# A graph network kernel with seven lots of sorted messages in place of five, clearing on ScalarE's queue, and two steps of VectorE moved to TensorE and ScalarE

## The chip, the core and the metric

The kernel runs on one core of one Trainium2 chip, as one program. The metric is the device time in microseconds from start to end. The engines are TensorE (PE), VectorE (DVE), ScalarE (ACT), GpSimd (POOL) and SyncE (SP); each runs its own instructions in the order in which they are written and waits on semaphores for the others. SP, ACT and POOL also issue transfers (DMA), each on a queue of its own; the core has 16 DMA engines.

## The reference

3125 nodes with 128 features, 53125 edges sorted by `dst`. Two layers, each with a residual; the first multiplies by edge weights and sums, the second is a softmax over the edges that end at a node, feature by feature, with an MLP behind it.

```python
h = jnp.maximum(_layernorm(x, axis=-1), 0.0)
# first layer: side[r] = sum over edges with src == r of edge_weight * h[dst]
gathered = vals[:, None] * x[cols]            # vals = edge_weight, cols = dst
side = jax.ops.segment_sum(gathered, rows, num_segments=n)      # rows = src
light_out = (emb + N_LAYERS * side) / (N_LAYERS + 1)            # 0.25 h + 0.75 side
x = x + light_out
h = jnp.maximum(_layernorm(x, axis=-1), 0.0)
# second layer
m = node_feats[src] + edge_feats
ex = jnp.exp(m - segment_max(m, dst)[dst])
agg = segment_sum(m * ex / segment_sum(ex, dst)[dst], dst)
x = x + relu(agg @ mlp_w.T + mlp_b) * scale + node_feats
```

## The kernel before

**Tiles.** Nodes stand in 25 blocks of 125 on the partitions (`xs`, `hs`); seven chunks of up to four blocks (`CHUNKS`) are what the norm works on. Edges stand in 104 groups of 512, four to a partition (`LANES`). The core works in three stages.

**Start.** SP loads x by chunks. VectorE takes mean and variance, ScalarE the root and the normalised h, GpSimd the last block of each chunk (`norm_last`). SP writes h to HBM as `h_table`, 112 partitions and then the other 13 of each chunk (L504). VectorE works out from `src` which of the 25 blocks an edge's row belongs to (`block_g`), the numbers of batches and blocks (`block_col`, `lot_col`), and the place of every message in a table sorted by block (`count_blocks`, `find_places`, `keep_places`), helped by small products of TensorE: `spread_blocks` (L896), `sum_base` (L906), `sum_places` (L916), and the turning of lists (`turn_list`, L889).

**First layer, 104 steps.** The groups are taken in the order `ORDER`, class by class: 13 classes of eight groups, every 13th group forming a class. In step n SP loads a window of 64 rows of `h_table` (`hwin`, L535; up to eight ahead), VectorE marks which row of the window each edge reads (`mark_near`, L1266), TensorE multiplies (L989, result in `ps_b`), ScalarE weighs the result into one of eight slots of `msg` (L759), and GpSimd scatters the 512 messages to their places in HBM in four indirect transfers (`sorted_table`, L674). ScalarE takes a slot again when its scatter of eight steps before has landed.

Classes form lots, given as (classes, partitions, rows a partition, least count). A block has partitions x rows places in a lot. When all of a lot's messages have landed, its blocks are loaded back to a ring of six slots of up to eight rows (`load_unit`, L522; what fits a slot is a unit), VectorE compares each row's node number with the 125 nodes of the block (`pick_unit`, L1244), TensorE sums the rows with that as its weights (`sum_unit`, L938: as many products for a block as the lot has rows; each is two matmul instructions in the trace), and VectorE adds the sums to `xs` (`add_side`, L1257). `SPANS` gives the steps in which a lot's units run. The places beyond a lot's least count have to be zero, so they are cleared first from a tile of zeros (`clear_lot`, L494) on SP's queue: lot 0 at the start, lots 1 to 4 at SP's steps 2, 12, 16 and 20. In step 6 VectorE adds 0.25 h to xs in one instruction (L1306), in step 10 it zeroes the 6378 columns `acc_t` of the second layer's sums (L1310). The last lot's units run after the last step, with every other comparison on GpSimd (L685). Then comes the second norm, and `h2_table` is written.

**Second layer.** For each group GpSimd gathers rows of `h2_table` (L695, four indirect transfers), and the other engines do the softmax in running form and the sums; behind it stand the MLP and the output. The branch `out_of_windows` isn't taken.

The order on each engine is the order of the text below; the numbers that shift work between steps are `SPANS`, `AHEAD` (4, how many steps ahead of its sums a unit is loaded) and `CLEAR_STEPS`.

## Time and profile before

| | us |
|---|---|
| median of 3 runs (lowest, highest) | 1181.49 (1180.3, 1184.05) |
| profiled execution | 1183.9 |
| its span, first to last instruction | 1182.1 |
| first scatter begins | 32.24 |
| last scatter begins | 573.59 |
| first gather begins | 616.55 |
| busy: PE, DVE, ACT, POOL | 925.1, 730.5, 565.3, 838.6 |

The span is what the rows are measured in; some 2 us lie around it. A matmul's busy time is modelled, so 925.1 us of TensorE do not mean that it is the limit. For that the chain of waits and the idle times of each engine are read, stage by stage.

### The profile page before, as it was taken

What the parts mean: (1) busy time and instruction counts of PE and PEld (TensorE: products, weight loads), DVE (VectorE), ACT (ScalarE), POOL (GpSimd) and SP (SyncE); (2) the same over time, 40 slices, a digit from 0 to 9 for tenths busy, and PEclk for the clock granted to TensorE, in tenths of its full rate; (3) what the DMA queues carried; (4) which work ended last, traced back from release to release, by engine and by line L of the source; (5) the groups of instructions that cost most, each with busy time, mean ns of one, the idle gap of its engine ahead of it and who ended that gap; (6) DMA issues with size and microseconds to landing.
All of it is one profiled execution on the core that took longest, in us unless ns stands there. A gap on an engine that the chain in (4) does not pass through costs nothing.

```text
span 1182.1 us, 19309 instructions
## 1 busy us (share of the span) xinstructions
PE 925.1 (78%) x5311; PEld 760.2 (64%) x5311; DVE 730.5 (62%) x1109; ACT 565.3 (48%) x1760; POOL 838.6 (71%) x902
## 2 busy tenths in 40 slices
PE   2576999975899995997736778777787877788885
PEld 1454876653788884887734666666666666667664
DVE  7263544422365553466465777788777877777884
ACT  3222233222122222121044777777777777778874
POOL 5487777777777777777447777777777777777741
PEclk9999955555587876699876999999999999998988
DMA  7798531111665625568433333333333433333312
GB/s 197 177 203 210 171 92 62 61 63 59 175 162 136 182 78 150 152 195 237 138 97 77 105 102 107 105 107 104 107 106 105 107 106 104 104 103 102 90 36 56
DMA packets 83738, 142.70 MB, mean 121 GB/s; under 512 B 18941, under 2 KB 44067, under 8 KB 83671
## 3 DMA queue, kind: packets, MB, share of 16 engines
q1 hardware_dynamic: 56231, 85.78, 27.9%
q0 software_dynamic: 26624, 55.43, 16.0%
q10 hardware_dynamic: 816, 0.70, 0.2%
q8 instruction: 29, 0.48, 0.2%
q14 instruction: 38, 0.31, 0.1%
HBM read 95.38 MB, written 46.46 MB: 120 GB/s over the span
## 4 chain that ended last, share of the span: by engine, by line
POOL 46%; PE 26%; issue 17%; DMA 5%; DVE 3%; ACT 2%; SPq 0%; ACTq 0%; POOLq 0%; DVEq 0%
POOL msg L695 32%; POOL sorted_table L674 13%; PE ps_sum L938 12%; PE ps_b L989 7%; DMA ring<-sorted_table 3%; PE ps_cap L916 2%; PE ps_mt L945 2%; DMA sorted_table<-msg,place_t 1%; ACT hs L723 1%; POOL bank L685 1%; PE ps_sum L1040 1%; DVE bank L1266 1%; DVE bank L1244 1%; DMA xs<-in_x_dram 0%; DMA msg<-h_table,rows 0%
## 5 line engine op out<-in xcount | busy, mean ns | idle before, releaser
L674 POOL DMA_INDIRECT sorted_table<-msg,place_t x416 | 407.5, 980 | 147.8 <-issue 122.6
L695 POOL DMA_INDIRECT msg<-h_table,rows x416 | 396.3, 953 | 138.1 <-issue 125.9
L759 ACT ACTIVATE msg<-ps_b,w_t 128x128 f32<-128x128 f32 x416 | 118.4, 367 | 269.9 <-PE ps_b L989 269.9
L1040 PEld LDWEIGHTS ps_sum<-bank 128*128 128x128 f32 x1664 | 208.1, 196 | 55.9 <-issue 51.4
L938 PE MATMUL ps_sum<-ring,bank 112*125 112x128 f32 (+2 forms) x1150 | 181.1, 326 | 53.9 <-DVE bank L1244 35.3
L989 PE MATMUL ps_b<-hwin,bank 64*128 64x128 f32 x832 | 181.4, 383 | 45.5 <-DVE bank L1266 17.1
L938 PEld LDWEIGHTS ps_sum<-ring,bank 112*125 112x125 f32 (+2 forms) x1150 | 170.8, 235 | 62.3 <-issue 49.1
L1040 PE MATMUL ps_sum<-bank 128*128 128x64 f32 x1664 | 202.4, 276 | 1.6 <-DVE bank L1405 1.6
L1266 DVE TENSOR_SCALAR bank<-ps_mt,part_col 64x512 f32<-64x512 f32 x104 | 77.2, 742 | 202.2 <-PE ps_mt L945 202.2
L989 PEld LDWEIGHTS ps_b<-hwin,bank 64*128 64x128 f32 x832 | 154.9, 276 | 68.1 <-DVE bank L1266 32.0
L1398 DVE TENSOR_TENSOR_SCAN bank<-ps_cap,bank 128x511 f32<-128x511 f32 x104 | 133.1, 1280 | 3.7
L1421 DVE TENSOR_TENSOR m<-m,msg 128x512 f32<-128x512 f32 x104 | 72.4, 696 | 100.6 <-DMA msg<-h_table,rows 100.6
L1394 DVE TENSOR_TENSOR_SCAN bank<-ps_cap,bank 128x512 f32<-128x512 f32 x104 | 132.6, 1275 | 2.0 <-ACT bank L775 1.6
L1018 PE MATMUL ps_cap<-cap_g,identb 104*128 104x512 bf16 x104 | 42.3, 407 | 100.4 <-DVE bank L1398 100.4
L1244 DVE TENSOR_TENSOR bank<-ps_mt,ring 112x875 f32<-112x875 f32 (+4 forms) x74 | 82.0, 1117 | 62.6 <-DMA ring<-sorted_table 43.4
L1028 PE MATMUL ps_b<-m,minus 128*128 128x512 f32 x208 | 114.3, 633 | 0.0
L782 ACT ACTIVATE far<-iota_w,rel_minus 128x64 f32<-128x64 f32 x416 | 110.6, 341 | 0.0
L775 ACT COPY bank<-ps_mt 128x512 f32<-128x512 f32 x104 | 61.0, 587 | 63.3 <-PE ps_mt L1050 63.2
L1018 PEld LDWEIGHTS ps_cap<-cap_g,identb 104*128 (+1 forms) x104 | 10.2, 98 | 122.1 <-issue 101.5
L1050 PE MATMUL ps_mt<-ident,m 128*128 128x128 f32 x416 | 65.5, 282 | 18.0 <-DVE m L1421 18.0
L753 ACT COPY msg<-low_t 128x4 f32<-128x4 f32 x104 | 21.6, 208 | 112.2 <-DMA sorted_table<-msg,place_t 112.2
L1405 DVE TENSOR_TENSOR bank<-m,ps_b 128x512 f32<-128x512 f32 x104 | 69.2, 666 | 8.9 <-ACT ps_b L822 8.5
(153 smaller groups left out, 1027.4 us busy)
## 6 DMA issues: line engine op xcount, KB each, us to landing
m<-in_edge_attr_dram SPq DMA_DIRECT2D x103, 256.0 KB
ring<-sorted_table SPq DMA_DIRECT2D x25, 495.0 KB
ring<-sorted_table SPq DMA_DIRECT2D x25, 404.2 KB
sorted_table<-msg,place_t POOLq DMA_INDIRECT x416
msg<-h_table,rows POOLq DMA_INDIRECT x416
ring<-sorted_table SPq DMA_DIRECT2D x12, 470.2 KB
ring<-sorted_table SPq DMA_DIRECT2D x12, 462.0 KB
sorted_table<-m SPq DMA_DIRECT2D x1, 3712.5 KB, 23.1
```

Of the source, the lines that this page charges most:

```text
L674: nc.gpsimd.indirect_dma_start(sorted_table[:, :], bass.IndirectOffsetOnAxis(ap=place_t[:, n, j:j + 1], axis=0), msg[:, s, j, :], None).th ...
L695: nc.gpsimd.indirect_dma_start(gathered[:, g % LANDING, j, :], None, h2_table[:, :], bass.IndirectOffsetOnAxis(ap=rows[:, g, j:j + 1], axi ...
L759: copied = nc.scalar.activation(msg[:, s, j, 0:D], ps_b[:, b, j, :], ACT.Copy, scale=w_t[:, g, j:j + 1])
L782: nc.scalar.activation(far[:, j, :], iota_w[:, :], ACT.Abs, bias=rel_minus[:, bass.ds(g, 1), j:j + 1].rearrange("p a j -> p (a j)")) \
L938: mm = pe.matmul(ps_sum[0:NP_, k % 2, at:at + D], picks[0:of, t, i * wide + r, :], ring[0:of, u % RING, i * wide + r, 0:D], start=(r == 0) ...
L989: mm = pe.matmul(ps_b[:, b, j, :], here[:, b, j, :], hwin[:, s, :], start=True, stop=True)
L1028: pe.matmul(ps_b[:, b, :, :].rearrange("p j c -> p (j c)"), minus[:, :], m[:, (k - 2) % SLOTS, :, :].rearrange("p j c -> p (j c)"), start= ...
L1040: mm = pe.matmul(ps_sum[:, b, q * WINDOW:(q + 1) * WINDOW], ec[:, b, q, j, :], oh[:, b, j, :], start=(j == 0), stop=(j == LANES - 1))
L1244: nc.vector.tensor_tensor(picks[0:of, u % PICKS, 0:wide, :], nodes[0:of, :].rearrange("p (a n) -> p a n", a=1) .to_broadcast([of, wide, NP_]),
L1266: nc.vector.tensor_scalar(here[:, n % 2, :, :], ps_mt[0:WINDOW, 0, :].rearrange("p (e j) -> p j e", j=LANES), part_col[0:WINDOW, 0:1], Non ...
L1394: nc.vector.tensor_tensor_scan(now, ps_cap[:, 0, :], mt[:, b, :], before, ALU.min, ALU.max).then_inc(scan_done, 1)
L1398: nc.vector.tensor_tensor_scan(back, ps_cap[:, 0, GROUP - 1:0:-1], back, mx[:, c, GROUP - 1:GROUP], ALU.min, ALU.max) \
```

## The change

The five lots become seven, of 1, 2, 3, 3, 2, 1 and 1 classes, with rows 2, 4, 5, 5, 4, 2, 2; 97 units take the place of 77, and 25 x 24 = 600 products of sums that of 575. The clearings go to ScalarE's queue: lot 0 behind its loads of lists, the others behind its steps 2, 8, 12, 16, 20 and 24. The short part of h (13 partitions) is written by GpSimd between its pieces of the norm, the other part still by SP. 0.25 h is added by TensorE: a tile `quarter` with 0.25 on its diagonal multiplies h of a block into the sums of lot 0 (25 products more), while 0.75 moves into the weights `w_t`. ScalarE zeroes `acc_t` in eight parts in steps 32 to 39. VectorE adds a lot's sums before it compares the next units. At the start VectorE works out the block numbers behind the statistics of the first chunk and `near_g` behind `base_row`; TensorE spreads the blocks first, and `sum_base` comes before the turning of `low_f`. The first eight loads of edge features go from SP's steps 24 to 31 to 40 to 47. Some semaphores are merged.

```diff
-LOTS = ((1, 114, 2, 100), (5, 120, 8, 672), (4, 112, 7, 528), (2, 112, 4, 224), (1, 114, 2, 100))
+LOTS = ((1, 114, 2, 100), (2, 112, 4, 224), (3, 120, 5, 376), (3, 120, 5, 376), (2, 112, 4, 224), (1, 114, 2, 100),
+        (1, 114, 2, 100))
+ZERO_CUTS = 8
...
-    SPANS = ((16, 24), (56, 84), (88, 108), (108, 114))
+    SPANS = ((16, 28), (32, 52), (56, 78), (80, 96), (96, 107), (107, 111))
...
-            CLEAR_STEPS = (2, 12, 16, 20)
...
-                        sp.wait_ge(h_written, 32 * NCH)
+                        sp.wait_ge(h_written, 16 * NCH)
+                        sp.wait_ge(short_written, 16 * NCH)
...
+            def write_short(c, ch):
+
+                pool.wait_ge(h_done, ch[-1] - c)
+                pool.wait_ge(h_last, c + 1)
+                nc.gpsimd.dma_start(blocks(h_table[0:N, :])[WIDE:NP_, ch[0]:ch[-1] + 1, :],
+                                    hs[WIDE:NP_, ch[0]:ch[-1] + 1, :]).then_inc(short_written, 16)
+
             for c, ch in enumerate(CHUNKS):
                 norm_last(c, ch, shift_done, h_raw, h_last)
+                if c >= 1:
+                    write_short(c - 1, CHUNKS[c - 1])
+            write_short(NCH - 1, CHUNKS[-1])
...
+            CLEAR_STEPS = (2, 8, 12, 16, 20, 24)
+
+            def clear_lot(q):
+                act.dma_start(spare_places(q), zeros[0:CLEARERS, 0:CLEAR_ROWS[q] * ROW]
+                             .rearrange("p (a c) -> p a c", a=1).to_broadcast([CLEARERS, NBLK, CLEAR_ROWS[q] * ROW])) \
+                  .then_inc(cleared[q], 16)
+
+            act.wait_ge(zeroed, 1)
+            clear_lot(0)
             normalize(0, h_done, 1)
...
+                if n in CLEAR_STEPS:
+                    clear_lot(1 + CLEAR_STEPS.index(n))
+                if n in range(32, 32 + ZERO_CUTS):
+                    n0, n1 = COLS * (n - 32) // ZERO_CUTS, COLS * (n - 31) // ZERO_CUTS
+                    nc.scalar.copy(acc_t[:, :, n0:n1], zero_col[:, 0:1].rearrange("p (a c) -> p a c", a=1)
+                                   .to_broadcast([P, 2, n1 - n0])).then_inc(acc_zero, 1)
...
+                    if q == 0:
+                        pe.matmul(ps_sum[0:NP_, k % 2, at:at + D], quarter[0:NP_, 0:NP_], hs[:, a, :],
+                                  start=True, stop=False)
...
-                if n == 6:
-
-                    dve.wait_ge(h_done, NBLK - NCH)
-                    dve.wait_ge(h_last, NCH)
-                    nc.vector.scalar_tensor_tensor(out=xs[0:NP_, :, :], in0=hs[:, :, :], scalar=0.25,
-                                                   in1=xs[0:NP_, :, :], op0=ALU.mult, op1=ALU.add).then_inc(xh_done, 1)
-                    dve.wait_ge(xh_done, 1)
                 if n == 10:
-                    nc.vector.memset(acc_t[:, :, :], 0.0).then_inc(acc_zero, 1)
...
```

SP's queue at the beginning of the 104 steps, before: `h_table<-hs` is the last write of h, each `hwin` a step's window, `sorted_table<-m` a clearing.

```order
L504 DMA h_table<-hs 13x128
L531 TENSOR_LOAD base_row
L531 ISA x2
L535 ISA
L535 DMA hwin<-h_table 64x128
L531 TENSOR_LOAD base_row
L531 ISA x2
L535 ISA
L535 DMA hwin<-h_table 64x128
```

```order
L535 DMA hwin<-h_table 64x128
L494 DMA sorted_table<-m 32x25x1188
L531 TENSOR_LOAD base_row
L531 ISA x2
L535 ISA
L535 DMA hwin<-h_table 64x128
```

The second piece is steps 2 and 3. ScalarE's instructions of steps 2 and 3 after the change:

```order
L770 ACTIVATE msg<-ps_b,w_t 128x128 x4
L743 DMA sorted_table<-m 32x25x924
L761 COPY msg<-zero_col 128x4x3
L764 COPY msg<-low_t 128x4
L770 ACTIVATE msg<-ps_b,w_t 128x128 x4
```

The clearing of lot 1 has left its place between the windows of steps 2 and 3 on SP and stands between the messages of these steps on ScalarE.

VectorE in steps 5 to 10, before; L1266 marks the rows of a step's window, L1306 adds 0.25 h, L1310 zeroes the sums:

```order
L1231 TENSOR_SCALAR place_t<-ps_cap 128x16
L1306 SCALAR_TENSOR_TENSOR xs<-hs,xs 125x3200
L1266 TENSOR_SCALAR bank<-ps_mt,part_col 64x512 x2
L1205 TENSOR_SCALAR ps_cap<-ps_cap,block_col 100x512
L1207 SCALAR_TENSOR_TENSOR bank<-ps_cap,zero_col 100x512
L1266 TENSOR_SCALAR bank<-ps_mt,part_col 64x512
L1214 TENSOR_TENSOR base<-ps_cap,lot_col 100x1
L1220 TENSOR_TENSOR tally<-tally,bank 100x1
L1225 SCALAR_TENSOR_TENSOR bank<-bank,base,ps_cap 100x512
L1266 TENSOR_SCALAR bank<-ps_mt,part_col 64x512
L1231 TENSOR_SCALAR place_t<-ps_cap 128x16
L1310 MEMSET bank 128x6378
```

The same place after the change:

```order
L1260 TENSOR_SCALAR place_t<-ps_cap 128x16
L1295 TENSOR_SCALAR bank<-ps_mt,part_col 64x512 x2
L1234 TENSOR_SCALAR ps_cap<-ps_cap,block_col 100x512
L1236 SCALAR_TENSOR_TENSOR bank<-ps_cap,zero_col 100x512
L1295 TENSOR_SCALAR bank<-ps_mt,part_col 64x512
L1243 TENSOR_TENSOR base<-ps_cap,lot_col 100x1
L1249 TENSOR_TENSOR tally<-tally,bank 100x1
L1254 SCALAR_TENSOR_TENSOR bank<-bank,base,ps_cap 100x512
L1295 TENSOR_SCALAR bank<-ps_mt,part_col 64x512
L1260 TENSOR_SCALAR place_t<-ps_cap 128x16
L1333 TENSOR_SCALAR minus<-ident 128x128
L1334 TENSOR_SCALAR quarter<-ident 128x128
```

The two long instructions are gone from VectorE; `quarter` has come.

TensorE from its first instructions to the first product of step 0, before:

```order
L945 MATMUL ps_mt<-near_g,identb 64x512
L896 MATMUL ps_cap<-block_g,batches 100x512
L889 MATMUL ps_sum<-ident,w_g 128x104 x4
L889 MATMUL ps_sum<-ident,low_f 128x104 x4
L906 MATMUL ps_cap<-bank,later 100x1
L916 MATMUL ps_cap<-batch_of,bank 128x4 x4
L896 MATMUL ps_cap<-block_g,batches 100x512
L989 MATMUL ps_b<-hwin,bank 128x128 x4
```

and after:

```order
L914 MATMUL ps_cap<-block_g,batches 100x512
L970 MATMUL ps_mt<-near_g,identb 64x512
L907 MATMUL ps_sum<-ident,w_g 128x104 x4
L924 MATMUL ps_cap<-bank,later 100x1
L907 MATMUL ps_sum<-ident,low_f 128x104 x4
L934 MATMUL ps_cap<-batch_of,bank 128x4 x4
L914 MATMUL ps_cap<-block_g,batches 100x512
L1014 MATMUL ps_b<-hwin,bank 128x128 x4
```

The blocks are spread before the window's marks, and `sum_base` (L906, then L924) stands ahead of the turning of `low_f`.

## Rows read from the trace of the kernel before

**Rows 1.** Chain that ended last, from the page: shares of the span by engine.

```profile
POOL 46%; PE 26%; issue 17%; DMA 5%; DVE 3%; ACT 2%; SPq 0%; ACTq 0%; POOLq 0%; DVEq 0%
```

**Rows 2.** Timeline of POOL: start, duration (us), instruction, count, [idle before <- releaser].

```profile
9.59 0.44 POOL L659 TENSOR_SCALAR hs<-xs,rstd,shift 125x128 f32<-125x128 f32 x1
10.12 0.55 POOL L662 TENSOR_SCALAR hs<-hs 125x128 f32<-125x128 f32 x1
...
32.24 1.22 POOL L674 DMA_INDIRECT sorted_table<-msg,place_t  x1 [13.05 <-ACT msg L759]
...
55.85 0.96 POOL L674 DMA_INDIRECT sorted_table<-msg,place_t  x1 [8.51 <-ACT msg L759]
...
64.68 4.06 POOL L674 DMA_INDIRECT sorted_table<-msg,place_t  x1 [0.30 <-issue]
...
81.67 6.38 POOL L674 DMA_INDIRECT sorted_table<-msg,place_t  x1 [0.30 <-issue]
88.36 0.95 POOL L674 DMA_INDIRECT sorted_table<-msg,place_t  x1 [0.30 <-issue]
```

**Rows 3.** Timeline of SP's queue: issues of windows and of a clearing.

```profile
25.30 3.02 SPq L535 DMA_DIRECT2D hwin<-h_table  x3
28.36 0.58 SPq L494 DMA_DIRECT2D sorted_table<-m  x1
```

**Rows 4.** Timeline of PE: the products of steps 0 and 3.

```profile
28.69 2.07 PE L989 MATMUL ps_b<-hwin,bank 64*128 64x128 f32 x8
...
52.36 2.04 PE L989 MATMUL ps_b<-hwin,bank 64*128 64x128 f32 x8 [12.41 <-issue]
```

**Rows 5.** DMA issues (KB, us to landing); then tile h_table from 0 to 40 us.

```profile
sorted_table<-m SPq DMA_DIRECT2D x1, 3712.5 KB, 23.1
...
L504 SPq DMA_DIRECT2D h_table<-hs x14: 317/508/2470, 10.8 to 22.7; - x14
...
DMA to landing us min/median/max: 2.1/4.2/15.7
```

**Rows 6.** Timeline of DVE: the start, and the two long instructions.

```profile
20.23 0.13 DVE L1188 TENSOR_SCALAR block_col<-part_col 128x1 f32<-128x1 f32 x1
...
21.40 0.76 DVE L1205 TENSOR_SCALAR ps_cap<-ps_cap,block_col 100x512 f32<-100x512 f32 x1
...
25.23 0.16 DVE L1214 TENSOR_TENSOR base<-ps_cap,lot_col 100x1 f32<-100x1 f32 x1 [1.23 <-PE ps_cap L906]
...
64.42 3.49 DVE L1306 SCALAR_TENSOR_TENSOR xs<-hs,xs 125x3200 f32<-125x3200 f32 x1
...
81.78 5.37 DVE L1310 MEMSET bank<- 128x6378 f32 x1 [1.28 <-issue]
```

**Rows 7.** Timeline of POOL around the tail of the first layer.

```profile
573.59 0.95 POOL L674 DMA_INDIRECT sorted_table<-msg,place_t  x1 [0.30 <-issue]
...
600.29 4.62 POOL L685 TENSOR_SCALAR bank<-iota_n,ring 114x125 f32<-114x125 f32 x8 [3.06 <-DMA ring<-sorted_table]
616.55 1.84 POOL L695 DMA_INDIRECT msg<-h_table,rows  x1 [11.64 <-DMA h_table<-hs]
```

**Rows 8.** DMA queues (q1 SP, q0 scatters) from 64:68, 60:80, 60:100 us.

```profile
q1 hardware_dynamic: 186, 0.79, 97.1%
...
q0 software_dynamic: 246, 0.51, 7.7%
...
q1 hardware_dynamic: 2472, 6.89, 82.6%
q0 software_dynamic: 757, 1.58, 11.9%
```

**Rows 9.** Chain of waits in order of time: sum_places of steps 90 and 98.

```profile
471.41 1.96 PE ps_cap L916 x8
...
516.58 1.96 PE ps_cap L916 x8
```

**Rows 10.** Busy time (count) of PE, PEld, DVE, ACT, POOL; PEclk, DMA share, GB/s.

```profile
578.00:598.00 20.00, 13.60 (x115) 12.92 (x113) 12.24 (x30) 2.24 (x6) 9.27 (x16) 0.98 0.41 140
```

More of the change, by code:

```diff
@@ L217, in gnn_kernel @@
         minus = sb("minus", [P, P])
+        quarter = sb("quarter", [P, P])
         tally = sb("tally", [BN, len(LOTS)])
@@ L502, in _ @@
                 sp.wait_ge(h_last, c + 1)
-                for p0, p1 in PARTS:
-                    sp.dma_start(blocks(h_table[0:N, :])[p0:p1, ch[0]:ch[-1] + 1, :],
-                                 hs[p0:p1, ch[0]:ch[-1] + 1, :]).then_inc(h_written, 16)
+                sp.dma_start(blocks(h_table[0:N, :])[0:WIDE, ch[0]:ch[-1] + 1, :],
+                             hs[0:WIDE, ch[0]:ch[-1] + 1, :]).then_inc(h_written, 16)
             def load_group(slot, rows):
@@ L614, in _ @@
         def _(pool):
+            nc.gpsimd.iota(part_col[:, :], pattern=[[1, 1]], base=0, channel_multiplier=1,
+                           allow_small_or_imprecise_dtypes=True).then_inc(part_told, 1)
             nc.gpsimd.memset(prev_g[:, :], -1).then_inc(lists_set, 1)
@@ L946, in spread_near @@
                           start=True, stop=True).then_inc(near_spread, 1)
+            pe.wait_ge(marks_made, 5 + 2 * BATCH)
+            pe.wait_ge(blocks_told, 3)
+            pe.wait_ge(base_ready, 1)
+            spread_blocks(0)
             pe.wait_ge(near_done, 1)
             spread_near(0)
-            pe.wait_ge(marks_made, 5 + 2 * BATCH)
-            pe.wait_ge(blocks_told, 3)
-            spread_blocks(0)
             pe.wait_ge(lists_loaded, 16 * 9)
             turn_list(w_g, ps_sum[:, 0, :])
+            sum_base(0)
             pe.wait_ge(low_done, 1)
             turn_list(low_f, ps_sum[:, 1, :])
-            pe.wait_ge(base_ready, 1)
-            sum_base(0)
             sum_places(0)
@@ L1330, in _ @@
                       .then_inc(reach_done, 1)
-                for u in units_at(n + 1):
-                    pick_unit(u)
                 for q in range(LAST):
@@ L1336, in _ @@
                             add_side(q, c)
+                for u in units_at(n + 1):
+                    pick_unit(u)
                 if n == G:
```

105 lines of the change are left out of this document (53 added, 52 removed).

## The prediction

> **What bounds the kernel now.** I read the chain of work that ended last first: GpSimd holds 46% of it, far more than TensorE's 26% [rows 1]. GpSimd issues 416 scatters of messages (four to a step, 104 steps) and later 416 gathers. The timeline of GpSimd comes next: a scatter takes 0.96 us with a gap of 0.30 us before it [rows 2], so a step takes 4 x 1.26 = 5.05 us. There the reader is to see what departs from that: 13.05 us of idling ahead of the first scatter, which is the start; 8.51 us ahead of step 3, at 55.85 us; and two scatters that are not late but long, 4.06 us at 64.68 and 6.38 us at 81.67. From 88.36 us on it keeps its pace to the last scatter at 573.59 [rows 7], so no other engine binds there, and what the change does to TensorE, VectorE or ScalarE in the middle is worth nothing unless it makes GpSimd wait. What counts is the start, those three places, and the tail from the last scatter to the first gather, 616.55 - 574.54 = 42.0 us [rows 7]. The gather stage and all after it are unchanged.
>
> **The wait at step 3 goes: -8.2 us.** TensorE starts step 3 at 52.36 us after 12.41 us of standing idle [rows 4]. Its window of h (hwin, 32 KB) was issued on SP's queue behind the clearing of lot 1, issued at 28.36 us [rows 3], 3712.5 KB, 23.1 us to landing [rows 5]: 28.4 + 23.1 = 51.5 us. The change issues this clearing on ScalarE's queue, after step 2's messages (about 40 us by the old times). By then SP, which runs up to eight windows ahead, has issued those of the first ten steps, and the later ones stand in a queue of their own. GpSimd then finds step 3's message ready and pays only the gap: 8.51 - 0.30 = 8.21 us. What is late next is GpSimd itself.
>
> Against this speaks a rule of the Trainium skill (Trainium Kernel Development and Optimization, Key Constraints): transfers issued from SP, ACT and POOL share the same 16 DMA engines, and spreading them over issuers saves only the sequencer's issue time. By that the 8.2 us would stay. The page DMA: Bandwidth & Descriptors of the Trainium skill (Queues, rings and completion order) has each DMA engine take turns between queues packet by packet, by which the windows no longer wait for the whole clearing; no row of this trace has a window and a clearing on different queues.
>
> **The two long scatters go: -8.5 us.** The scatter at 64.68 us stood as long as VectorE's addition of 0.25 h to xs (64.42 to 67.91), the one at 81.67 as long as its zeroing of the sums (81.78 to 87.15) [rows 6]; each ended 0.8 to 0.9 us after it. Both are taken from VectorE. The gain is (4.06 - 0.96) + (6.38 - 0.96) = 3.10 + 5.42 = 8.52 us. In their place ScalarE makes eight copies of 1/8 of the sums at steps 32 to 39 (0.67 us each if the 5.37 us are kept, inside steps of 5.05 us), and TensorE 25 more products in lot 0. The clearings that run at the same time are the other suspect; but SP's queue, the clearings above all, holds 82.6% of the DMA engines' time from 60 to 100 us [rows 8], and the scatters from 88.36 us on run beside it and keep 0.96 us.
>
> The Trainium skill has a mechanism for it (SBUF — State Buffer, SBUF: two separate sides): VectorE and GpSimd share a port pair that one instruction holds to its end. The trace agrees by the two ends above. That ScalarE's zeroing cannot hold GpSimd follows from that page of the Trainium skill, as it gives ScalarE ports of its own; no row here shows it.
>
> **The start: +1.4 us, between -2.3 and +5.** Two chains meet at TensorE's first product of step 0, at 28.69 us [rows 4]. The chain of places gets shorter: VectorE's block numbers (20.23 to 21.40 us) go ahead, and sum_base no longer stands behind the turning of low_f on TensorE, so that it runs beside low_f on VectorE. The base, read at 25.23 us after a wait of 1.23 us, then comes right behind low_f, at 25.23 - 1.17 - 1.23 = 22.8, say 22.9 us [rows 6]: -2.3 us. The other chain is h_table, after which the windows are issued at 25.30 us [rows 3]. Seven short writes move to GpSimd, five of them between its pieces of the norm. A GpSimd write of this kind isn't in the trace. From below I take SP's median issue, 508 ns [rows 5]; from above GpSimd's indirect transfer with its gap, 1.26 us. With 1.26: the norm pieces begin at 9.59 us and take 1.08 us a chunk [rows 2], so the last piece ends at 9.59 + 7 x 1.08 + 5 x 1.26 = 23.5, the last write is issued by 26.0 and lands at 28.1 (shortest landing 2.1 us [rows 5]); the window issued then lands at 30.1, 1.4 us after 28.69. With 0.51 this chain isn't late and the other's -2.3 holds. I take +1.4, since the upper row is of the same engine and queue. Some 4 us more could come from lot 0's clearing, which now competes with the loads of x instead of following them: 1.69 MB at 0.79 MB in 4 us [rows 8] are 8.5 us, of which half would fall on x.
>
> **The middle: 0, if TensorE keeps ahead.** Its densest stretch now is steps 90 to 98, with 1.25 x 14 = 17.5 instructions of sums a step: 45.2 / 8 = 5.65 us a step, more than GpSimd's 5.05 [rows 9]. At 471.41 us it is at step 90 while GpSimd is at 104 - (574.5 - 471.4) / 5.05 = 83.6, so TensorE leads by 6.4 steps; at 516.58 us the lead is 98 - 92.5 = 5.5 steps, so eight dense steps cost 0.9. Afterwards lots 3 and 4 give 25 x 10 / 16 = 15.6 instructions a step over steps 80 to 96 and some 19 over 96 to 104: 24 steps about as dense, which cost 24 / 8 x 0.9 = 2.7 of some 6.4 steps. Lot 0's units hold 24 instructions instead of 16 with the quarter, but over 12 steps instead of 8: 12.5 a step, as before. Each new boundary of lots has the same distance from its lot's end, eight steps or more, as the old ones. So all of TensorE's added work, VectorE's added comparisons and ScalarE's six clearings and eight copies are hidden behind GpSimd's 5.05 us; the cover is a lead of three steps or more, and a step of it that is missing would cost up to 5 us.
>
> **The tail: 0, between -1 and +9.** The last lot keeps its shape. Its loads begin once the last scatter has landed (about 577) and run evenly, DMA share 0.41 and 140 GB/s from 578 to 598 us [rows 10]; GpSimd's pick of the last full unit waits for one until 600.29 [rows 7]. TensorE's lateness with the lot before is therefore hidden already, and doing that lot sooner gains nothing: the loads are late next, as they are today. If TensorE reached step 104 late, the loads of the new lot 5 would still stand in SP's queue at the last scatter: 3.0 MB at 140 GB/s are 21 us, of which I count up to 9.
>
> **The sum.** -8.21 - 8.52 + 1.4 = -15.3 us. The profiled execution took 1183.9 us (span 1182.1), which gives 1168.6. It lies 2.4 us above the median of the runs, 1181.49: 1166.2 for a median, which I predict.
>
> **Rivals.** (1) *The clearing still holds up the windows*, from another queue: from 64 to 68 us, as a clearing begins, not one scatter landed, though scatters have their own queue; over 60 to 80 us 0.51 MB of them landed, where 20 / 1.26 x 67.6 KB = 1.07 MB would be wanted [rows 8]. Against it: eight windows ahead are over 28 us of TensorE's steps. Then the 8.2 us stay: 1174.4. (2) *Clearing starves the scatters*, the case of slower. The clearings after the first grow from 11.8 to 15.2 MB and no longer stop for SP's other work; at 0.79 MB in 4 us they last 77 us, in which GpSimd wants to issue 61 scatters. If they land as over 60 to 80 us, 0.51 MB / 67.6 KB / 20 us = 0.38 a us, 29 land. If GpSimd's queue holds eight, it loses 61 - 29 - 8 = 24 issues x 1.26 = 30 us: 1196. Against it: over 60 to 100 us, nearly all of it beside clearing, 1.58 MB landed, 0.58 a us [rows 8], by which 8 issues are lost, 10 us: 1176. It turns into slower below a landing rate of about 0.5 a us held through all of the clearing; above 0.69 nothing is lost. (3) *Lot 0's clearing delays x* by 4 us: 1170. (4) *The tail's loads collide*: 1175. (5) *It doesn't do what it says at 64 and 81 us*, since the clearing and not VectorE held GpSimd: the 8.5 us stay, 1174.7.
>
> **Chances.** The forecast, with either price of the start: 0.58. Rival (1) 0.09, (2) 0.12, (3) 0.11, (4) 0.04, (5) 0.06. The low end takes the start's -2.3 and the tail's -1: 1181.5 - 16.7 - 3.3 = 1161.5. The high end, 1178, takes in rivals (1), (3), (4), (5) and the mild form of (2). About 0.3% (3.5 us) is what a measurement can tell from no change. Slower by more needs the harsh form of (2): 0.07; within 0.3% (its middle, or two rivals at once) 0.06; faster 0.87.
>
> **What would show it.** Right: no wait of GpSimd at step 3; scatters of 0.96 us throughout, so that the first and the last lie 415 x 1.2625 = 524 us apart (541.4 before); a first scatter near 33.6 us; 42 us from the last scatter's end to the first gather; a GpSimd write to h_table of about 1.26 us with its gap. Wrong: windows that take over 20 us to land; long scatters left beside clearings; waits of GpSimd for ScalarE between 80 and 150 us or ahead of the last scatter; a first scatter beyond 36 us. The forecast falls if scatters come to wait for messages anywhere in the middle.

## The result and the profile after

| | before | after |
|---|---|---|
| median, us (lowest, highest; 6 runs each) | 1183.09 (1180.3, 1187.33) | 1173.56 (1173.08, 1175.98) |
| span of the profiled execution | 1182.1 | 1171.5 |
| first scatter begins | 32.24 | 30.32 |
| last scatter begins | 573.59 | 565.17 |
| first gather begins | 616.55 | 607.67 |

The ratio is 0.9922, with a 95% interval of 0.9901 to 0.9943: 9.5 us faster. The forecast was 15.3 us, to 1166.2. The time lies in the range, and the direction is right. 5.8 us of the gain are missing; the other 1.6 us of the distance to 1166.2 are there because the kernel before took 1183.09 us here, not 1181.49.

The page of the changed kernel, its chain that ended last, against [rows 1]:

```profile
POOL 37%; PE 35%; issue 14%; DMA 7%; DVE 4%; ACT 2%; SPq 1%; ACTq 0%; DVEq 0%; POOLq 0%
```

GpSimd's share fell by nine points and TensorE's rose by nine. That doesn't size anything: nine points are 105 us, and a kernel below in which GpSimd waits for no message has 32% for GpSimd and 40% for TensorE (e1_clear_late), another 44% and 25% (e2_clear_fifths). What GpSimd waits for is read from its timeline in the changed kernel (start, duration, instruction, count, [idle before <- releaser]):

```profile
22.16 1.17 POOL L660 DMA_DIRECT2D h_table<-hs  x2 [0.40 <-POOL hs L654]
30.32 1.09 POOL L676 DMA_INDIRECT sorted_table<-msg,place_t  x1 [6.98 <-ACT msg L770]
...
45.61 0.95 POOL L676 DMA_INDIRECT sorted_table<-msg,place_t  x1 [0.30 <-issue]
...
144.29 0.96 POOL L676 DMA_INDIRECT sorted_table<-msg,place_t  x1 [8.12 <-ACT msg L770]
...
151.92 0.96 POOL L676 DMA_INDIRECT sorted_table<-msg,place_t  x1 [2.88 <-ACT msg L770]
...
565.17 0.96 POOL L676 DMA_INDIRECT sorted_table<-msg,place_t  x1 [0.30 <-issue]
577.01 4.65 POOL L687 TENSOR_SCALAR bank<-iota_n,ring 114x125 f32<-114x125 f32 x8 [10.88 <-DMA ring<-sorted_table]
...
607.67 1.88 POOL L697 DMA_INDIRECT msg<-h_table,rows  x1 [12.42 <-DMA h_table<-hs]
```

Set beside [rows 2] and [rows 7]: the wait at step 3 is gone (8.21 us over the gap), and so are the scatters of 4.06 and 6.38 us (8.52 us). The start is 1.92 us earlier. New are two waits for messages at 144.29 and 151.92 us: (8.12 - 0.30) + (2.88 - 0.30) = 10.4 us. From the last scatter's end to the first gather it is 607.67 - 566.13 = 41.5 us (42.0 before). The sum: -1.9 - 8.2 - 8.5 + 10.4 - 0.5 = -8.7 us, against -8.9 at the first gather; the second layer adds -1.7, to a span 10.6 us shorter. That -1.7 can't be booked as a gain of the change: over the profiled executions of all kernels here this last stretch varies between 562.6 and 568.8 us.

Who made the messages late is read one engine further back each time. ScalarE waits for TensorE, TensorE for VectorE, VectorE for a transfer. The timelines of ScalarE, VectorE and TensorE in the changed kernel:

```profile
142.88 1.14 ACT L770 ACTIVATE msg<-ps_b,w_t 128x128 f32<-128x128 f32 x4 [16.28 <-PE ps_b L1014]
```

```profile
100.55 1.20 DVE L1273 TENSOR_TENSOR bank<-ps_mt,ring 114x1000 f32<-114x1000 f32 x1 [16.49 <-DMA ring<-sorted_table]
...
135.27 1.20 DVE L1273 TENSOR_TENSOR bank<-ps_mt,ring 114x1000 f32<-114x1000 f32 x1 [8.64 <-DMA ring<-sorted_table]
```

```profile
101.96 0.76 PE L960 MATMUL ps_sum<-hs,quarter 125*125 125x128 f32 x2 [14.61 <-issue]
...
136.61 0.76 PE L960 MATMUL ps_sum<-hs,quarter 125*125 125x128 f32 x2 [10.18 <-DVE bank L1273]
```

The chain of waits in order of time gives the two transfers, loads of lot 0 of 470 KB (start, us, what), and the DMA queues from 76 to 92 us what ran beside the first of them (packets, MB, share of the 16 engines; q10 is ScalarE's queue with the clearings, q0 the scatters, q1 SP's queue with loads and windows):

```profile
79.47 21.06 DMA ring<-sorted_table
...
115.26 19.98 DMA ring<-sorted_table
```

```profile
q10 hardware_dynamic: 723, 2.61, 78.0%
q0 software_dynamic: 409, 0.88, 16.9%
q1 hardware_dynamic: 316, 0.18, 3.7%
```

The clearings take 78% of the engines' time, and SP's queue moves 0.18 MB in 16 us. The scatters land 0.88 MB in these 16 us, 13 of 67.6 KB, as many as GpSimd issues. In the 16 us before, from 60 to 76, they didn't keep up; GpSimd issued 14 (0.95 MB), and landed were

```profile
q0 software_dynamic: 239, 0.49, 9.2%
```

GpSimd never waited for that, so rival (2) cost it nothing. The first load has to wait for lot 0's last scatter, and is issued at 79.47 us, 2.5 us later than with the clearings moved (76.98 us in e1_clear_late, below). The larger part is the load's own 21 us. So what the clearing makes late, at GpSimd's cost, is not the scatters but the loads that TensorE's sums need. TensorE stands still for 14.6 + 10.2 us with the next step's products queued behind the sums, and its lead over GpSimd is used up.

### The profile page after: what moved, and what is told of

The parts are those of the page before. It is cut to its first block, busy times and chain, and to the rows that moved or that the text cites. A ratio compares the mean times of both kernels' runs of the same rounds, so it can differ in the third digit from the quotient of the medians.

```text
span 1171.5 us, 19644 instructions
## 1 busy us (share of the span) xinstructions
PE 942.1 (80%) x5407; PEld 781.8 (67%) x5407; DVE 732.7 (63%) x1148; ACT 571.5 (49%) x1768; POOL 835.2 (71%) x909
## 4 chain that ended last, share of the span: by engine, by line
POOL 37%; PE 35%; issue 14%; DMA 7%; DVE 4%; ACT 2%; SPq 1%; ACTq 0%; DVEq 0%; POOLq 0%
POOL msg L697 33%; PE ps_sum L963 15%; PE ps_b L1014 10%; DMA ring<-sorted_table 6%; PE ps_cap L934 3%; PE ps_mt L970 3%; POOL sorted_table L676 3%; DVE bank L1295 1%; POOL bank L687 1%; PE ps_sum L960 1%; DMA sorted_table<-msg,place_t 1%; PE ps_cap L914 1%; DVE bank L1273 0%; DVE stats L1188 0%; PE ps_sum L1065 0%
## 5 line engine op out<-in xcount | busy, mean ns | idle before, releaser
L676 POOL DMA_INDIRECT sorted_table<-msg,place_t x416 | 398.9, 959 | 143.9 <-issue 122.3
L963 PE MATMUL ps_sum<-ring,bank 120*125 120x128 f32 (+2 forms) x1200 | 213.6, 347 | 36.0 <-DVE bank L1273 21.3
L963 PEld LDWEIGHTS ps_sum<-ring,bank 120*125 120x125 f32 (+2 forms) x1200 | 200.3, 255 | 44.8 <-issue 36.3
L1014 PE MATMUL ps_b<-hwin,bank 64*128 64x128 f32 x832 | 168.9, 363 | 13.3 <-DVE bank L1295 12.7
L1014 PEld LDWEIGHTS ps_b<-hwin,bank 64*128 64x128 f32 x832 | 143.6, 258 | 34.1 <-DVE bank L1295 22.2
L1273 DVE TENSOR_TENSOR bank<-ps_mt,ring 120x625 f32<-120x625 f32 (+4 forms) x94 | 87.7, 944 | 67.9 <-DMA ring<-sorted_table 66.8
L1043 PEld LDWEIGHTS ps_cap<-cap_g,identb 104*128 (+1 forms) x104 | 10.2, 98 | 124.1 <-issue 99.6
L1051 PEld LDWEIGHTS ps_b<-ident,bank 128*128 128x128 f32 x416 | 67.1, 205 | 4.5 <-issue 1.7
```

The lines of the kernel that those rows point to most:

```text
L676: nc.gpsimd.indirect_dma_start(sorted_table[:, :], bass.IndirectOffsetOnAxis(ap=place_t[:, n, j:j + 1], axis=0), msg[:, s, j, :], None).th ...
L963: mm = pe.matmul(ps_sum[0:NP_, k % 2, at:at + D], picks[0:of, t, i * wide + r, :], ring[0:of, u % RING, i * wide + r, 0:D], start=(r == 0 ...
L1014: mm = pe.matmul(ps_b[:, b, j, :], here[:, b, j, :], hwin[:, s, :], start=True, stop=True)
L1273: nc.vector.tensor_tensor(picks[0:of, u % PICKS, 0:wide, :], nodes[0:of, :].rearrange("p (a n) -> p a n", a=1) .to_broadcast([of, wide, NP_]),
```

## The experiments

**Clearings in time, not in size.** Two kernels keep all work of the changed kernel and alter when the clearings run. The first moves the last four behind lot 0's loads, and with them the first loads of edge features, from SP's steps 40 to 47 to 56 to 63, as these wait for every clearing. (Lot 0's loads stand in SP's steps 20 to 30, which SP, up to eight steps ahead, reaches while the other engines are at 12 to 22.)

```diff
-            CLEAR_STEPS = (2, 8, 12, 16, 20, 24)
+            CLEAR_STEPS = (2, 6, 27, 29, 31, 33)
...
-                if n in range(5 * SLOTS, 6 * SLOTS):
+                if n in range(7 * SLOTS, 8 * SLOTS):
```

> The changed kernel with its clearings moved in time alone: those of lots 3 to 6 at ScalarE's steps 27, 29, 31 and 33 in place of 12, 16, 20 and 24 (lot 2's at 6 in place of 8), so that most of lot 0's loads (issued in SP's steps 12 to 23) meet no clearing; the first edge features are loaded at SP's steps 56 to 63. Theory 1, the clearings on ScalarE's queue starve lot 0's loads on SP's queue, TensorE stands still for 14.6 and 10.2 us and GpSimd then waits 8.12 + 2.88 us at the scatters of 144.29 and 151.92 us: both waits go and nothing takes their place, since by steps 28 to 36 TensorE is ahead by more than lot 1's first loads can be late; 1173.6 - 10.4 = about 1163 us. Theory 2, the 25 products of the quarter and lot 0's units cost TensorE its lead: the waits stay where they are, 1173.6 within 1.5 us. If the starving only moves to lot 1's loads, new waits of GpSimd stand between 170 and 220 us and the time is between the two.

Measured: 1163.57 us (1162.22 to 1164.67), ratio 0.9831 (0.9807 to 0.9856). After the first scatter GpSimd waits for no message up to the last scatter, at 554.72 us, 10.45 us sooner than in the changed kernel. Its DMA queues from 76 to 92 us, and VectorE's first comparison:

```profile
q1 hardware_dynamic: 1595, 1.46, 30.5%
q0 software_dynamic: 396, 0.83, 15.3%
```

```profile
83.97 1.18 DVE L1273 TENSOR_TENSOR bank<-ps_mt,ring 114x1000 f32<-114x1000 f32 x1
```

With no clearing beside them the loads get 1.46 MB instead of 0.18, and the comparison of 100.55 us comes at 83.97 us. TensorE's work is the same, 25 products of the quarter among it, and no wait is left. Theory 2 falls. Lot 1's first load now runs beside a clearing and takes 18.8 us (163.16 us on); no message is late for it, so TensorE's lead is large enough there.

The second cuts each clearing in five:

```diff
+            def clear_part(q, i):
+                act.dma_start(spare_places(q)[:, 5 * i:5 * i + 5, :], zeros[0:CLEARERS, 0:CLEAR_ROWS[q] * ROW]
+                             .rearrange("p (a c) -> p a c", a=1).to_broadcast([CLEARERS, 5, CLEAR_ROWS[q] * ROW])) \
+                  .then_inc(cleared[q], 16)
...
+                if 2 <= n < 2 + 5 * LAST:
+                    clear_part(1 + (n - 2) // 5, (n - 2) % 5)
```

> The changed kernel with each clearing cut into five of five blocks each, one piece behind each of ScalarE's steps 2 to 31 (lot 0's five together, where its one was). The bytes are the same, 15.2 MB behind lot 0's, but spread over 30 steps, about 0.5 MB a step of 5.05 us, where whole clearings keep the DMA engines at up to 1.3 MB in 8 us beside the scatters' 0.46 MB. Theory 1, whole clearings starve lot 0's loads: a piece holds them up for some 4 us and not for 20, GpSimd's waits at 144.29 and 151.92 us (10.4 us over the gaps) shrink below 3 us, and the time is 1163 to 1166 us. Theory 2, TensorE's added work is what takes its lead: 1173.6 within 1.5 us, both waits stay. Against theory 1 would also be a landing time of lot 0's loads that stays at 20 us with the pieces.

Measured: 1167.66 us (1166.59 to 1168.25). No wait for a message is left here either, and lot 0's first load takes 14.1 us instead of 21.1. Its time is 4.1 us above the first kernel's, of which 3.2 us are a later start (first scatter at 33.50 us). Its timeline of ScalarE and its queue shows why:

```profile
5.03 6.65 ACTq L742 DMA_DIRECT2D sorted_table<-m  x5
11.73 0.49 ACT L716 ACTIVATE std<-meanvar,eps_col 125x4 f32<-125x4 f32 x2 [8.00 <-issue]
```

Five issues in a row behind the loads of the lists took 6.65 us, where the single one took 0.34, and the norm stood behind them on ScalarE.

**VectorE's long instruction or the clearing?** The zeroing alone goes to ScalarE, in the kernel before:

```diff
+                if n in range(32, 40):
+                    n0, n1 = COLS * (n - 32) // 8, COLS * (n - 31) // 8
+                    nc.scalar.copy(acc_t[:, :, n0:n1], zero_col[:, 0:1].rearrange("p (a c) -> p a c", a=1)
+                                   .to_broadcast([P, 2, n1 - n0])).then_inc(acc_zero, 1)
...
-                    nc.vector.memset(acc_t[:, :, :], 0.0).then_inc(acc_zero, 1)
```

> The kernel before with one edit: the zeroing of the second layer's sums goes from VectorE's step 10 to ScalarE in eight parts behind its steps 32 to 39. Theory, VectorE's long instruction held GpSimd: the scatter near 81.7 us takes 0.96 us and not 6.38, the one near 64.7 us (VectorE's addition of 0.25 h, untouched) stays at about 4 us, and the time falls by 5.4 us, to about 1177.7 against 1183.1. Rival, the clearing that ran at the same time held it: the scatter stays over 6 us long and the time stays within 1 us. A third outcome is that the 5.4 us come back as a wait of GpSimd for ScalarE near step 11, which would show that TensorE was no more than that ahead.

Measured: 1181.02 us (1178.28 to 1188.68), ratio 0.9987 (0.9964 to 1.001): no difference that the times can tell, where 5.4 us were expected. POOL's timeline in it:

```profile
54.18 0.96 POOL L674 DMA_INDIRECT sorted_table<-msg,place_t  x1 [6.81 <-ACT msg L759]
63.02 4.05 POOL L674 DMA_INDIRECT sorted_table<-msg,place_t  x1 [0.30 <-issue]
129.02 0.96 POOL L674 DMA_INDIRECT sorted_table<-msg,place_t  x1 [1.31 <-ACT msg L759]
136.13 0.96 POOL L674 DMA_INDIRECT sorted_table<-msg,place_t  x1 [2.37 <-ACT msg L759]
```

The scatter of 6.38 us is gone and that of 4.05 us is left, as the theory had it. But of the 5.42 us, 3.1 come back at 129.02 and 136.13 us, nearer the third outcome. The last scatter begins 4.0 us sooner than before, but 1.7 us of that are a shorter wait at step 3. So in the kernel before TensorE had hardly a step to spare near step 18; GpSimd's own stalls hid it.

The next kernel settles the cause of the long scatters by shifting them. It is the kernel before with the clearings on ScalarE's queue:

```diff
-                sp.dma_start(spare_places(q), zeros[0:CLEARERS, 0:CLEAR_ROWS[q] * ROW]
+                act.dma_start(spare_places(q), zeros[0:CLEARERS, 0:CLEAR_ROWS[q] * ROW]
```

> The kernel before with one edit: its five clearings are issued on ScalarE's queue, lot 0's behind the loads of the lists and the others behind ScalarE's steps 2, 12, 16 and 20. Theory, the window of step 3 waited because it stood behind a clearing in SP's own queue: GpSimd's wait at 55.85 us (8.51 us) goes, which is -8.2 us; both long scatters (4.06 and 6.38 us) stay, since VectorE's two instructions stay. If lot 0's loads (SP's steps 12 to 19) are starved by clearings in ScalarE's queue as in the changed kernel, part of it is given back as a wait of GpSimd between 100 and 160 us: between 1175 us (nothing given back) and 1183 us (all). Rival, the clearing holds up windows from any queue: the wait at step 3 stays, 1183 us.

Measured: 1201.56 us (1199.74 to 1208.03), ratio 1.0167 (1.013 to 1.0205). The expectation missed: it was slower by 18 us, not 0 to 8 us faster. Its timelines of VectorE and of POOL:

```profile
52.88 3.49 DVE L1307 SCALAR_TENSOR_TENSOR xs<-hs,xs 125x3200 f32<-125x3200 f32 x1
...
70.24 5.37 DVE L1311 MEMSET bank<- 128x6378 f32 x1 [1.28 <-issue]
```

```profile
53.98 3.22 POOL L665 DMA_INDIRECT sorted_table<-msg,place_t  x1 [0.30 <-issue]
70.12 6.39 POOL L665 DMA_INDIRECT sorted_table<-msg,place_t  x1 [0.30 <-issue]
146.12 0.96 POOL L665 DMA_INDIRECT sorted_table<-msg,place_t  x1 [5.23 <-ACT msg L758]
172.96 0.95 POOL L665 DMA_INDIRECT sorted_table<-msg,place_t  x1 [22.10 <-ACT msg L758]
```

The wait at step 3 is gone. Both of VectorE's instructions come 11.5 us sooner than in [rows 6], and the long scatters moved with them, each ending 0.8 to 0.9 us after VectorE. From 66 to 78 us no clearing ran at all (scatters and windows 8.4% and 2.5% of the DMA engines' time), yet the scatter of 70.12 us took 6.39 us. So VectorE held GpSimd, and rival (5) is out. By the Trainium skill (SBUF — State Buffer, SBUF: two separate sides) VectorE takes the port pair that it shares with GpSimd in a two-port mode or, against an instruction of GpSimd that reads SBUF, with two inputs in SBUF. The addition (L1307) has two such inputs, and with it the trace agrees. The zeroing (L1311) has no input at all, and whether it ran in a two-port mode no run here shows; that it held the scatter is measured all the same, here and in e3_before_zero_act.

The 22.10 us have a cause of their own. The chain of waits in this kernel:

```profile
144.72 10.25 DMA sorted_table<-m
...
156.90 6.95 DMA ring<-sorted_table
```

In SP's step 24 the first load of edge features waits until all lots are cleared. The last clearing is now issued only by ScalarE, behind its step 20, at 144.72 us, and lands at 154.97. Until then SP issues nothing, and lot 0's last loads stand behind that wait. The 5.23 us at 146.12 us are the starving again: the load ahead of them took 22.8 us (115.09 us on). The change under study had moved the loads of edge features to SP's steps 40 to 47; that line, which I had passed over, is a condition of the move.

> The kernel before with its clearings on ScalarE's queue, as e4_before_clear_act (1201.6 us), but at ScalarE's steps 2, 27, 30 and 33 instead of 2, 12, 16 and 20 (and the first edge features loaded at SP's steps 56 to 63). Theory, the queue is good for the windows and the times of the clearings are what cost e4_before_clear_act 28 us of waits between 146 and 179 us: those go, step 3's wait stays away, both long scatters stay; 1183.1 - 8.2 = about 1175 us. Rival, with the five lots of before something else is late near 146 us: waits of more than 5 us stay there, over 1180 us.

```diff
-            CLEAR_STEPS = (2, 12, 16, 20)
+            CLEAR_STEPS = (2, 27, 30, 33)
...
-                if n in range(3 * SLOTS, 4 * SLOTS):
+                if n in range(7 * SLOTS, 8 * SLOTS):
```

Measured: 1176.76 us (1172.06 to 1179.02), ratio 0.994 (0.9919 to 0.996). All waits for messages are gone, both long scatters stay (3.23 and 6.38 us), and the last scatter begins at 564.37 us, 9.2 us sooner than before. The same five lots and the same queue: 25 us lie between clearing at the wrong and at the right time, together with the edge features' place; the two weren't tried apart.

**What the queue is worth inside the changed kernel.**

```diff
-                act.dma_start(spare_places(q), zeros[0:CLEARERS, 0:CLEAR_ROWS[q] * ROW]
+                sp.dma_start(spare_places(q), zeros[0:CLEARERS, 0:CLEAR_ROWS[q] * ROW]
```

> The changed kernel with its seven clearings issued on SP's queue again, lot 0's behind the write of the zero rows, the others behind the windows of SP's steps 2, 8, 12, 16, 20 and 24. It prices the move of the clearings inside the changed kernel, where the first clearing is 2887.5 KB and not 3712.5. Theory 1 (a load waits in SP's own queue for one whole clearing at most, while beside a clearing in ScalarE's queue it only gets what that leaves): GpSimd waits ahead of step 3, by 2887.5 KB at 161 KB a us = 18 us behind 27.5 us, so the window is there at about 47 us, and the wait is 3 to 4 us; the two waits at 144 and 152 us are smaller than 10.4 us together. Time 1166 to 1173 us against 1173.6. Rival, the queue doesn't matter for lot 0's loads, only the bytes: both waits stay at 10 us and step 3's is added, about 1177 us.

Measured: 1182.24 us (1178.78 to 1185.88), ratio 0.9991 (0.9971 to 1.001): the whole gain is gone, and the time lies above what either theory gave. POOL's timeline, the issue of lot 0's first load, and VectorE's first comparison of lot 0:

```profile
50.55 0.96 POOL L686 DMA_INDIRECT sorted_table<-msg,place_t  x1 [5.09 <-ACT msg L771]
124.31 0.96 POOL L686 DMA_INDIRECT sorted_table<-msg,place_t  x1 [8.29 <-ACT msg L771]
```

```profile
90.22 7.01 SPq L523 DMA_DIRECT2D ring<-sorted_table  x1
```

```profile
115.89 1.20 DVE L1272 TENSOR_TENSOR bank<-ps_mt,ring 114x1000 f32<-114x1000 f32 x1 [23.69 <-DMA ring<-sorted_table]
```

Step 3 waits (4.8 us over the gap, 3 to 4 were expected). But lot 0's first load, issued only at 90.22 us, is there at 115.89 us: in the clearings' own queue it is later than beside it. The waits add up to 16.5 us, with three small ones behind 140 us. Theory 1 was wrong in that part: the own queue is no refuge. What the loads want is a time with no clearing. Against the changed kernel the waits grew by 6.1 us; another 2.2 us of the longer span lie in the second layer, which the edit doesn't touch.

**The short writes of h.** In the changed kernel they go back to SP.

```diff
+                sp.dma_start(blocks(h_table[0:N, :])[WIDE:NP_, ch[0]:ch[-1] + 1, :],
+                             hs[WIDE:NP_, ch[0]:ch[-1] + 1, :]).then_inc(short_written, 16)
...
-                if c >= 1:
-                    write_short(c - 1, CHUNKS[c - 1])
-            write_short(NCH - 1, CHUNKS[-1])
```

> The changed kernel with the short writes of h (13 partitions a chunk) issued by SP behind the long ones, as in the kernel before. It splits the 1.92 us by which the first scatter came sooner. If the chain of h_table sets the first scatter, the windows are issued at about 25.3 us as before (24.59 changed) and the first scatter moves from 30.32 to about 31.0 us. If the chain of places sets it, the first scatter stays within 0.2 us of 30.32 us. The rest is as in the changed kernel, waits at 144 and 152 us included.

Measured (one run): 1171.98 us, windows issued at 22.77 us, first scatter at 30.05, and waits of 6.22 and 3.16 us in the middle. The windows come 1.8 us sooner and the first scatter only 0.3, so the chain of places sets the start. The 0.3 us are hardly a cost that can be told: with GpSimd's writes the first scatter is at 30.30 to 31.00 us in six executions (and at 33.50 in e2_clear_fifths, for the reason above), with SP's at 30.05 and 30.08 in two and at 34.74 in a third. In the kernel before the chain of places set the start as well. With nothing but its clearings on ScalarE's queue (e4_before_clear_act) the windows are issued 2.8 us sooner than in [rows 3], and the first scatter stays, at 32.25 us:

```profile
22.51 7.94 SPq L528 DMA_DIRECT2D hwin<-h_table  x7
```

**Seven lots or five**, on the kernel with late clearings:

```diff
-LOTS = ((1, 114, 2, 100), (2, 112, 4, 224), (3, 120, 5, 376), (3, 120, 5, 376), (2, 112, 4, 224), (1, 114, 2, 100),
-        (1, 114, 2, 100))
+LOTS = ((1, 114, 2, 100), (5, 120, 8, 672), (4, 112, 7, 528), (2, 112, 4, 224), (1, 114, 2, 100))
...
-    SPANS = ((16, 28), (32, 52), (56, 78), (80, 96), (96, 107), (107, 111))
+    SPANS = ((16, 24), (56, 84), (88, 108), (108, 114))
...
```

> The kernel of e1_clear_late (1163.6 us) with the five lots of the kernel before and their spans; clearings at ScalarE's steps 2, 27, 30 and 33. Lot 0's units run in steps 16 to 24 again, the last ones but one in steps 108 to 114. Theory, seven lots move sums to earlier steps that GpSimd's scatters hide anyway, so they are worth nothing in the middle: 1163.6 within 2 us. Rival, with lots 1 to 3 of up to five classes TensorE is late at step 104 and the loads of the last lot wait for ring slots: the stretch from the last scatter to the first gather is over 42 us, time 1166 to 1175 us. Third, lot 0's 24 instructions a unit over 8 steps instead of 12 (18.75 a step) cost GpSimd a wait near 140 us of up to 5 us.

Measured: 1167.31 us (1162.43 to 1171.17), ratio 0.986 (0.9818 to 0.9902), whose interval overlaps that of e1_clear_late: inconclusive. There is no wait for a message, so the third outcome is out. In its profile the stretch behind the last scatter is 42.7 us (41.1 with seven lots), but 5.1 us of the 8.8 by which its span is longer lie in the second layer, which the lots don't touch. What seven lots are worth stays open between nothing and some 4 us.

**The stretch behind the last scatter.** The lots of one class get 128 partitions instead of 114, first with late clearings:

```diff
-LOTS = ((1, 114, 2, 100), (2, 112, 4, 224), (3, 120, 5, 376), (3, 120, 5, 376), (2, 112, 4, 224), (1, 114, 2, 100),
-        (1, 114, 2, 100))
+LOTS = ((1, 128, 2, 96), (2, 112, 4, 224), (3, 120, 5, 376), (3, 120, 5, 376), (2, 112, 4, 224), (1, 128, 2, 96),
+        (1, 128, 2, 96))
```

> The kernel of e1_clear_late (1163.6 us) with the three lots of one class as 128 partitions instead of 114 (256 places a block instead of 228, 3.4 MB to load back instead of 3.0). The last lot's loads bound the stretch behind the last scatter: DMA share 0.41 and 140 GB/s from 557 to 581 us, GpSimd's comparisons wait for them three times (10.8, 2.2, 2.3 us). Theory, 114 partitions do not spread evenly over the 16 DMA engines and 128 do: the share rises above 0.7, 200 GB/s or more, the loads are done in 15 us instead of 21, and GpSimd's comparisons (4.62 us each) follow each other without waits; the stretch falls from 41 to 34 to 37 us, time 1157 to 1160 us. Rival, the HBM side or the row size sets 140 GB/s: the share stays near 0.41 and the larger lot takes 24 us, 1166 us.

Measured: 1156.03 us (1154.0 to 1157.86), ratio 0.9784 (0.9747 to 0.9821), 7.5 us below the kernel with late clearings. The intervals of the two ratios still overlap a little, but in the profiled executions the tail alone is 8.4 us shorter. Its stretch from 556 to 564 us (busy time and count of PE, PEld, DVE, ACT, POOL; PEclk, DMA share, GB/s), below it 8 us of e1_clear_late with 114 partitions, for which [rows 10] holds too; and POOL's timeline:

```profile
556.00:564.00 8.00, 1.49 (x7) 1.52 (x8) 1.20 (x1) 0.00 (x0) 1.26 (x3) 0.50 0.75 243
```

```profile
565.00:573.00 8.00, 4.77 (x23) 4.50 (x22) 3.05 (x10) 0.02 (x1) 4.65 (x8) 0.50 0.41 140
```

```profile
554.78 0.95 POOL L676 DMA_INDIRECT sorted_table<-msg,place_t  x1 [0.30 <-issue]
562.74 13.85 POOL L687 TENSOR_SCALAR bank<-iota_n,ring 128x125 f32<-128x125 f32 x24 [7.00 <-DMA ring<-sorted_table]
588.48 1.88 POOL L697 DMA_INDIRECT msg<-h_table,rows  x1 [11.90 <-DMA h_table<-hs]
```

GpSimd's comparisons now run without a gap, and the stretch is 588.48 - 555.73 = 32.8 us instead of 41.1. The forecast of the tail had taken "the loads are late next" for a fact of the size of the data; it was one of the shape of the transfer. How the shape does it, for one which of the 16 engines carry such a load, no view here shows.

The same lots with the changed kernel's own clearing times:

> The changed kernel, its clearings at its own steps (2, 8, 12, 16, 20, 24), with the three lots of one class as 128 partitions instead of 114. It asks why lot 0's loads crawl beside a clearing. The stretch behind the last scatter is worth -7.5 us in any case (e8_late_128 against e1_clear_late), so 1166 us if the two waits near 144 and 152 us stay at 10.4 us together. Theory 1a, 114 partitions put a load on few DMA engines, where it takes turns with the clearing's large packets, and 128 spread it over all: a load beside a clearing takes 8 to 10 us instead of 20, the waits fall below 3 us, time 1156 to 1159 us. Theory 1b, any load beside a clearing gets little whatever its spread: loads take 20 us and more (they are an eighth larger), the waits stay at 10 us, about 1166 us.

Measured: 1160.74 us (1158.41 to 1164.15), between the two. The first load beside a clearing takes as long as ever, by the chain of waits:

```profile
79.69 19.88 DMA ring<-sorted_table
```

For that load theory 1b holds. But only one wait of GpSimd is left, 2.92 us at 144.87 us: VectorE waits for loads 18.5 us in three places from 60 to 165 us, where it was 30.6 us in four, and the load at the next clearing takes 14.5 us instead of 20.0. So the spread helps the loads that follow and not the first; why they differ wasn't tried.

**The best version.** e8_late_128 with the short writes on SP:

> The kernel of e8_late_128 (1156.0 us) with the short writes of h on SP again, as in e6_short_sp, where the windows were issued at 22.77 us instead of 24.59 and the first scatter began at 30.05 instead of 30.32 us. Theory, the chain of places sets the first scatter and the short writes on GpSimd cost it 0.3 us: 1155.7 us, a first scatter near 30.1 us. Rival, with GpSimd's part gone nothing changes: within 0.3 us either way, which the times can't tell apart. It is the best version so far and is timed in five rounds for that.

Measured: 1155.72 us (1152.9 to 1159.33), ratio 0.9772 (0.9749 to 0.9795), 27.8 us faster than before; the 0.3 us can't be told. In the profiled execution the first scatter began at 34.74 us: SP's issues of x took 5.59 us (3.94 in e6_short_sp), x 7.1 us to landing, and GpSimd's last pieces of the norm waited for it. It looks like rival (3) in a single execution. A last kernel makes lot 0's clearing smaller again:

```diff
-LOTS = ((1, 128, 2, 96), (2, 112, 4, 224), (3, 120, 5, 376), (3, 120, 5, 376), (2, 112, 4, 224), (1, 128, 2, 96),
+LOTS = ((1, 114, 2, 100), (2, 112, 4, 224), (3, 120, 5, 376), (3, 120, 5, 376), (2, 112, 4, 224), (1, 128, 2, 96),
```

> The kernel of e10_late_128_short_sp (1155.7 us) with lot 0 as 114 partitions again, only lots 5 and 6 as 128. Lot 0's clearing is then 1650 KB at the start instead of 2062.5, and its 13 loads smaller. In the profile of e10_late_128_short_sp the loads of x landed 7.1 us after issue (5.3 in the changed kernel) and the first scatter came at 34.74 instead of 30.05 us. Theory, the larger clearing beside the loads of x is what delays the start in some executions: the first scatter is at 30.0 to 30.5 us, the median falls by 1 to 3 us, to about 1154 us, and the spread of the runs (1152.9 to 1159.3) narrows to 3 us. Rival, the delay comes and goes by itself: median and spread stay, 1155.7 within 1 us.

Measured: 1160.56 us (1157.65 to 1164.92) where the kernel before took 1186.97: ratio 0.9781 (0.9754 to 0.9807), the same as e10_late_128_short_sp. The first scatter is at 30.08 us, but x again took 6.9 us to landing, and GpSimd waits 0.65 and 2.48 us at 237.82 and 245.04 us, as lot 1's units run. The theory isn't borne out; whether the delay at the start hangs on the clearing's size stays open.

## Why the prediction was right or wrong

- *The wait at step 3 goes, -8.2 us*: right, in size too. Windows issued beside a clearing on another queue are there in time: from 60 to 76 us, beside clearings, they took 10.4 us to landing at the median, far less than 23.1 us and less than their lead:

```profile
hwin<-h_table SPq DMA_DIRECT2D x4, 32.0 KB, 10.4
```

  The rule that spreading transfers over issuers saves only issue time (the Trainium skill, Trainium Kernel Development and Optimization, Key Constraints) isn't borne out here: with the queue alone put back, step 3 waits again, 4.8 us, and 8.7 us are lost in all. Rival (1) is out.
- *The two long scatters go, -8.5 us*: right. The shift of the long scatters with VectorE's instructions shows the cause.
- *The start, +1.4 us*: wrong in sign, -1.9 us. The chain of places was right (the base is read at 23.09 us, 22.9 forecast). The mis-sized term is GpSimd's write: I priced it at 1.26 us by an indirect transfer and it took 0.60 (0.85 the longest). The lower bound, 0.51, was the nearer row. With 0.65 us a write and its gap the forecast's own sum has the last write issued by 21.7 us; it was issued by 23.3, as GpSimd's pieces of the norm took longer than 1.08 us. Nor did this chain set the start in the kernel before (e4_before_clear_act), where the forecast saw the two meet. Rival (3) didn't come in the changed kernel: GpSimd's first piece began at 9.30 us, 9.59 before. The tile h_table, the first window's issue and TensorE's first product in the changed kernel:

```profile
L660 POOL DMA_DIRECT2D h_table<-hs x7: 574/599/848, 12.0 to 22.8; - x7
```

```profile
24.59 5.46 SPq L529 DMA_DIRECT2D hwin<-h_table  x5
```

```profile
26.80 2.04 PE L1014 MATMUL ps_b<-hwin,bank 64*128 64x128 f32 x8 [0.16 <-DMA hwin<-h_table]
```

  The product waits 0.16 us for its window: both chains now end together, 1.9 us ahead of [rows 4].
- *The middle, 0, if TensorE keeps ahead*: this is the step that failed, by 10.4 us. The lead was reckoned from TensorE's instructions in steps 80 to 104, and for lot 0 from the same count per step. That its inputs come by transfers on the same DMA engines as 15.2 MB of clearing didn't enter. The rival on starving was laid on the scatters, which landed late for a while (0.49 MB of 0.95 from 60 to 76 us) and cost GpSimd nothing, and not on SP's loads, which took 21.1 and 20.0 us. Without this step -8.2 - 8.5 - 1.9 - 0.5 = -19.1 remain, 1164.0 from the 1183.09 us, and e1_clear_late took 1163.6. That the gain missed the forecast by 5.8 us only is partly luck: the start came out 3.3 us better than booked, which took back a third of the 10.4.
- *The tail, 0, between -1 and +9*: right, -0.5 us; rival (4) is out.
- *Of what would show it*: no wait at step 3 and no long scatter came true; "waits of GpSimd for ScalarE between 80 and 150 us" was named as the sign of a wrong forecast, and that is where they stood.

## What to carry to other kernels

When a large transfer is taken off a queue on which something waited, ask what it now runs beside, transfer by transfer, and place it where nothing with a short lead is being loaded: here that was worth 10 us and cost a few lines. A stall on the bounding engine hides how little the others are ahead; before a gain from removing it is booked, read the lead at the next dense place. And where an engine waits for a load at a DMA share of 0.41, look at the shape of the transfer before calling it a limit.
